# GpSimd takes the sum of token tiles 0 and 1 ahead of the second norm's power; three VectorE instructions change form

## The edit

GpSimd's order within an iteration changes: pair 0 (tiles 0 and 1) is added between the first half of the gathers and the power of the second norm. Pair 1 stays behind the low part of the keys. On VectorE, the scaling of the rows (`norm_apply`) becomes one tensor_tensor over 512 columns where it was two scalar_tensor_tensor over 256, and the low parts of the queries and of the activations (`query_lo`, `act_lo`) become tensor_tensor where they were scalar_tensor_tensor with a factor of 1.0. The one instruction of the scaling leaves one step fewer in the norm's chain of semaphores (6 for 7).

```diff
-        LN_STEPS, SOFT_STEPS, ADD_STEPS, SETUP_STEPS = 7, 7, 8, 11
+        LN_STEPS, SOFT_STEPS, ADD_STEPS, SETUP_STEPS = 6, 7, 8, 11
...
+            def key_remainder(eng, g):
+
+                eng.wait_ge(feature_hi_ready, 2 * g + 1)
+                G.tensor_tensor(key_lo[:, :], feature["k"][:, :], key_hi[:, :].bitcast(fp32), ALU.subtract)\
+                    .then_inc(feature_ready, 1)
...
                 if more:
                     gather(eng, i + 1, 0, i)
+                if ffn:
+                    add_pair(0)
                 if attend:
                     inverse_root(eng, 2, i - LAG_ATTEND)
                 if more:
                     gather(eng, i + 1, 1, i)
                 if runs(i, LAG_FEATURES):
-                    eng.wait_ge(feature_hi_ready, 2 * (i - LAG_FEATURES) + 1)
-                    G.tensor_tensor(key_lo[:, :], feature["k"][:, :], key_hi[:, :].bitcast(fp32), ALU.subtract)\
-                        .then_inc(feature_ready, 1)
-                if ffn:
-                    add_pair(0)
+                    key_remainder(eng, i - LAG_FEATURES)
+                if ffn:
                     add_pair(1)
                 if runs(i, LAG_CONV):
                     inverse_root(eng, 1, i)
...
-                V.scalar_tensor_tensor(query_lo[:, :], feature["q"][:, :], 1.0, query_hi[:, :].bitcast(fp32),
-                                       ALU.mult, ALU.subtract).then_inc(feature_ready, 1)
+                V.tensor_tensor(query_lo[:, :], feature["q"][:, :], query_hi[:, :].bitcast(fp32),
+                                ALU.subtract).then_inc(feature_ready, 1)
...
             def norm_apply(eng, s, g):
 
+                chain = Chain(eng, chain_ln[s], g, LN_STEPS, done=5)
                 eng.wait_ge(rstd_ready[s], g + 1)
-                for half in range(2):
-                    at = slice(half * GT // 2, (half + 1) * GT // 2)
-                    V.scalar_tensor_tensor(scaled[s][:, :, half, :], tiles_of(h_all, g)[:, at, :], 1.0,
-                                           over_last(rstd[s][:, at], D), ALU.mult, ALU.mult)\
-                        .then_inc(chain_ln[s], 1)
+                chain(V.tensor_tensor(scaled[s][:, :, :, :].rearrange("p s h d -> p h s d"),
+                                      tiles_of(h_all, g).rearrange("p (h s) d -> p h s d", h=2),
+                                      over_last(rstd[s][:, :], D).rearrange("p (h s) d -> p h s d", h=2), ALU.mult))
+                chain.end()
...
-                            V.scalar_tensor_tensor(act_part(act_lo, n), act_part(act, n), 1.0,
-                                                   act_part(act_hi, n).bitcast(fp32), ALU.mult, ALU.subtract)\
-                                .then_inc(split_ready, 1)
+                            V.tensor_tensor(act_part(act_lo, n), act_part(act, n), act_part(act_hi, n).bitcast(fp32),
+                                            ALU.subtract).then_inc(split_ready, 1)
```

More of the change, by code:

```diff
@@ L445, in inverse_root @@
                     .then_inc(rstd_ready[s], 1)
+            def key_remainder(eng, g):
+                eng.wait_ge(feature_hi_ready, 2 * g + 1)
+                G.tensor_tensor(key_lo[:, :], feature["k"][:, :], key_hi[:, :].bitcast(fp32), ALU.subtract)\
+                    .then_inc(feature_ready, 1)
             def body(eng, i):
-                attend, ffn, more = runs(i, LAG_ATTEND), runs(i, LAG_FFN), runs(i + 1, LAG_CONV)
+                conv, attend, ffn, more = (runs(j, lag) for j, lag in
+                                           ((i, LAG_CONV), (i, LAG_ATTEND), (i, LAG_FFN), (i + 1, LAG_CONV)))
                 g = i - LAG_FFN
```

## The program it belongs to

```python
offsets = jnp.arange(-4, 5)
idx = jnp.clip(x[..., None] + offsets, 0, 50256)
h = jnp.einsum('btkh,ohk->bto', emb[idx], W) + b            # nine embedding rows per token

def layernorm(x):                                           # mean, variance, power -1/2
    m, v = x.mean(-1, keepdims=True), x.var(-1, keepdims=True)
    return (x - m) / jnp.sqrt(v + 1e-5)

n = layernorm(h)                                            # the first norm
key_phase, query_phase = encode(n)                          # two tanh layers each, times pi
value = n @ vw.T + vb
mem_real = cumsum(cos(key_phase)[..., None] * value[:, :, None, :], axis=1)
mem_imag = cumsum(sin(key_phase)[..., None] * value[:, :, None, :], axis=1)
h = h + (mem_real * cos(query_phase)[..., None] + mem_imag * sin(query_phase)[..., None]).sum(2) / norm

n = layernorm(h)                                            # the second norm
H = gelu(n @ W1 + b1)                                       # 256 wide
probs = softmax(H @ Wg + bg)                                # 8 experts
e = argmax(probs)
out = h + probs[e] * (H @ Wd[e] + bd[e])
```

## The kernel as it stood

| what | before |
|---|---|
| time, median of 3 runs | 638.29 us (637.39 to 638.82) |
| profiled execution | 636.9 us, span 634.9 us |
| TensorE (PE) busy | 563.0 us, 89% |
| VectorE (DVE) busy | 480.4 us, 76% |
| GpSimd (POOL) busy | 406.1 us, 64% |
| ScalarE (ACT) busy | 344.7 us, 54% |
| from one first gather of an iteration to the next (`carrier` at 310.05 and 345.03 us) | 34.98 us |
| the three additions of one pair (L455, L457, L458), mean | 1306 + 768 + 493 ns |
| GpSimd's idle time before the power (L444), 32 times | 106.5 us, all released by VectorE's `variance` |
| `mean_square` (L733) on VectorE, second norm (at 315.34 us) and first norm (at 331.67 us) | 0.17 us and 1.12 us |
| end of the first half of the gathers (L428) in the same iteration | 315.56 us |

### Profiler output for the unedited kernel

The page is one execution under the profiler, slowest core; times in us unless marked ns, Lnnn a source line. Parts: engine busy times, 40 slices in busy tenths (PEclk is TensorE's granted clock), DMA queues, the critical chain, the costliest instruction groups (busy, mean ns, idle before and its releaser), DMA issues.

```text
span 634.9 us, 11637 instructions
## 1 busy us (share of the span) xinstructions
PE 563.0 (89%) x3690; PEld 380.3 (60%) x3690; DVE 480.4 (76%) x1001; ACT 344.7 (54%) x563; POOL 406.1 (64%) x435
## 2 busy tenths in 40 slices
PE   2876789999999999999999999999999999896875
PEld 2544557675656667676756566675767565563643
DVE  4035667797979888787979798887879797979662
ACT  1444476565756566565657565665656575543130
POOL 6560552967768595858677685958587764619437
PEclk9995989999999999999999999999999999989778
DMA  5740222232140313232321403132323200000000
GB/s 155 205 136 30 77 74 75 76 92 76 39 126 17 110 38 91 74 91 74 85 80 37 128 15 106 44 91 74 91 74 79 87 19 0 18 1 1 18 17 18
DMA packets 32891, 43.45 MB, mean 68 GB/s; under 512 B 24423, under 2 KB 24679, under 8 KB 32871
## 3 DMA queue, kind: packets, MB, share of 16 engines
q0 software_dynamic: 10240, 37.76, 20.5%
q1 hardware_dynamic: 22630, 5.43, 4.0%
HBM read 38.98 MB, written 4.19 MB: 68 GB/s over the span
## 4 chain that ended last, share of the span: by engine, by line
POOL 31%; PE 25%; issue 24%; ACT 8%; DVE 8%; DMA 1%; POOLq 1%; DVEq 1%
POOL window L428 14%; PE bank L1018 8%; POOL add L455 5%; PE bank L993 4%; POOL rstd L444 4%; DVE scaled L749 3%; POOL add L457 3%; ACT L586 3%; POOL key_lo L470 2%; PE bank L1141 2%; PE bank L1003 2%; PE bank L977 2%; POOL expert_out L458 2%; PE bank L969 2%; POOL carrier L425 1%
## 5 line engine op out<-in xcount | busy, mean ns | idle before, releaser
L428 POOL DMA_INDIRECT window<-in_emb,start x128 | 130.2, 1017 | 39.3 <-issue 36.9
L444 POOL TENSOR_TENSOR rstd<-variance,minus_half 128x8 f32<-128x8 f32 x32 | 54.2, 1693 | 106.5 <-DVE variance L742 106.5
L1018 PE MATMUL bank<-down_hi,act_hi 128*128 128x512 f32 x256 | 110.2, 431 | 4.6 <-DVE logits L868 3.4
L769 DVE TENSOR_TENSOR picked<-bank,weight 128x512 f32<-128x512 f32 x128 | 87.2, 690 | 30.7 <-PE bank L1018 26.9
L515 ACT ACTIVATE window_t<-bank 128x512 f32<-128x512 f32 (+1 forms) x156 | 87.5, 593 | 40.7 <-PE bank L993 40.6
L993 PE MATMUL bank<-ident,window 128*128 128x128 f32 (+1 forms) x640 | 97.3, 292 | 9.1 <-DVE picked L769 3.5
L1018 PE MATMUL bank<-down_lo,act_hi 128*128 128x512 f32 x256 | 104.6, 409 | 0.0
L1018 PE MATMUL bank<-down_hi,act_lo 128*128 128x512 f32 x256 | 104.1, 407 | 0.0
L455 POOL TENSOR_TENSOR add<-picked 128x512 f32<-128x512 f32 x64 | 83.6, 1306 | 11.6 <-DVE picked L769 11.5
L993 PEld LDWEIGHTS bank<-ident,window 128*128 128x128 f32 (+1 forms) x640 | 73.6, 149 | 28.2 <-issue 7.8
L1003 PE MATMUL bank<-window_t,conv_wt 128*64 128x512 f32 (+1 forms) x320 | 73.0, 602 | 1.5 <-ACT window_t L515 1.5
(11 more groups left out here) (159 smaller groups left out, 1065.6 us busy)
## 6 DMA issues: line engine op xcount, KB each, us to landing
out_h<-result SPq DMA_DIRECT2D x16, 256.0 KB
window<-in_emb,start POOLq DMA_INDIRECT x128, 3.9
picked<-in_wd SPq DMA_DIRECT2D x2, 256.0 KB
picked<-in_bd SPq DMA_DIRECT2D x16, 2.0 KB
picked<-in_conv_w SPq DMA_DIRECT2D x1, 144.0 KB
conv_wt<-in_conv_w SPq DMA_DIRECT2D x1, 128.0 KB
picked<-in_w SPq DMA_DIRECT2D x2, 64.0 KB
x_rows<-in_x SPq DMA_DIRECT2D x1, 64.0 KB, 1.9
```

The lines of the kernel that those rows point to most:

```text
L428: eng.indirect_dma_start(out=window[:, t, 0:WINDOW], out_offset=None, in_=emb, in_offset=bass.IndirectOffsetOnAxis(ap=start8[:, t:t + 1], ...
L444: G.tensor_tensor(rstd[s][:, :], variance[s][:, :], minus_half[:, :], ALU.pow)\
L769: V.tensor_tensor(picked[:, t, :].rearrange("p (e d) -> p e d", e=EXPERTS), bank[BANK_OF[job]][:, :].rearrange("p (e d) -> p e d", e=EXPERTS),
L1018: last = T.matmul(bank[b][:, :], a[:, k, cols], w[:, k, :], start=(k == 0 and n == 0), stop=(k == 1 and n == 2))
```

## Expected

The prediction took TensorE to bound the loop, at 34.98 us per iteration. A gain of 0.7 to 1.1 us in each of 13 full iterations, 9 to 14 us, led to 627.5 us, range 621 to 635.

## Measured

The kernel now needs 3.0% less time.

| what | before | after |
|---|---|---|
| time, median of 4 runs each | 638.56 us (637.39 to 638.92) | 619.10 us (617.29 to 621.13) |
| ratio, 95% interval | | 0.9699 (0.9664 to 0.9734) |
| profiled execution, its span | 636.9 us, 634.9 us | 621.13 us, 619.4 us |
| one iteration of the loop, from `result` to `result` on GpSimd, median of 11 | 34.98 us | 33.73 us |
| PE / DVE / ACT / POOL busy | 563.0 / 480.4 / 344.7 / 406.1 us | 560.3 / 474.1 / 344.1 / 412.1 us |

The kernel is 3.0% faster, 19.5 us by the medians. So 3.7 us of the difference of the medians lie in executions without a trace.

The account below looks back on a forecast made before the run.

Parts of the forecast that it names:

- the moved pair costs nothing: GpSimd, second norm: pair 0's additions, 2.6 us, fit into the 4.70 us wait for the variance; nothing behind expected to notice.
- The delay of the second norm's power: GpSimd, second norm: pair 0 ends near 320.4 and delays the power by 0.1 to 0.4 us.
- the first norm's power comes about 0.95 us earlier: First norm: without an addition beside the mean square (1.12 against 0.17 us), variance, power and last picked tile come 0.95 us earlier.
- the scaling: VectorE, behind the first norm's power: one instruction, stopped once instead of twice, gains some 0.4 us more.
- the sum: Whole loop: 0.7 to 1.1 us gained per iteration over 13 full iterations, 9 to 14 us, some turning into waits elsewhere.
- The first term: TensorE, first norm: can use the 1.1 us that it waits, 0.35 us for the last picked tile, 0.75 for scaled rows.
- The second term: End of the kernel: no gain of its own forecast; only the 13 full iterations were counted.

## Review

### Why the prediction was off: the place of the gain was right, its size too small

**The main cause.** TensorE no longer waits for what comes out of the first norm. The loop fell from 34.98 to 33.73 us, over 11 iterations 13.24 of the 15.5 us by which the two traces differ. An iteration can be cut at three starts (medians of nine iterations): from ScalarE's copy of `h_all` to the power it was 4.40 us and is 3.55 us, from the power to TensorE's transposes of the scaled rows 4.22 and 3.62 us, and from there to the next copy 26.35 and 26.54 us. So 0.85 us were gained ahead of the power, 0.60 us behind it, and 0.19 us were lost elsewhere. The gain ahead of the power is VectorE's mean square, which took 1.12 us beside an addition of GpSimd and takes 0.17 us now; the gain behind it is the scaling, 1.65 us in one instruction where two took 2.25 us.

Both parts of the change had a share in it. With pair 0 moved alone, the kernel took 626.3 us and the loop 34.06 us; with the scaling in one instruction alone, 628.4 us and 34.33 us; with the low parts as tensor_tensor alone, 637.1 us and 34.98 us. The kernel before took 637.6 us beside them. The ratios of the first two, 0.9811 and 0.9854, have the product 0.9668; the whole change has 0.9699 (0.9664 to 0.9734).

**Right for the loop: the moved pair costs nothing.** The prediction put it into GpSimd's wait of 4.70 us. With the pair left out of the kernel after altogether, the loop takes 33.75 us for 33.73 us. The delay of the second norm's power was mis-sized, 0.1 to 0.4 us forecast and 0.61 us measured (from the square sums' start to the power 1.77 us for 1.16 us): the pair holds the power 0.21 us in GpSimd's queue, and it stops the variance beside it, 0.57 for 0.17 us, which the prediction did not have. Nothing behind it in the loop noticed.

**Right, with a limit that it did not name: the first norm's power comes about 0.95 us earlier.** The prediction said that the additions stop VectorE's mean square, 1.12 for 0.17 us, and that this stop held the power. From the copy of `h_all` to the power it was 4.42 us in one iteration, with the pair moved alone 3.45 us, 0.97 us less. But taking away the stop alone isn't enough. With the square left out and the pair in its old place, the mean square took 0.16 us, yet the way to the power shrank only to 3.89 us and the loop took 34.48 us. The 0.44 us between went back to the pair that still stood there: some 0.24 us as a stop of the variance, the next instruction of the chain with two inputs (0.40 for 0.17 us), and 0.20 us as GpSimd's queue ahead of the power.

The Trainium skill, "SBUF — State Buffer", section "Who interferes with whom", says that a VectorE instruction with two inputs in SBUF contends with a GpSimd instruction that reads SBUF, and that tensor_reduce never does on trn2. The traces agree: the mean square with two inputs took 1.12 us beside an addition that had begun 0.20 us earlier, the tensor_reduce in its place 0.16 us beside one that had begun 0.22 us earlier.

**Mis-sized: the scaling.** The prediction gave the one instruction 0.4 us. From the power's start to TensorE's transposes of the scaled rows it was 4.22 us; with the scaling in one alone 3.61 us, 0.61 us less, and in the kernel after 3.62 us. The instruction itself took 1.65 us where the two took 2.25 us.

**The step that failed: the sum, and in it two terms.** The prediction took the gain per iteration as 0.7 to 1.1 us, capped by the two idle times of TensorE that it read, 0.35 and 0.75 us; its 627.5 us stand for 0.83 us in each of 13 iterations, and it put everything else, the end of the kernel too, at nothing.

The first term is the cap. Measured were 1.25 us per iteration, and the idle times were too small a measure of what their stretches could give. Before, then after (start us, length us):

```profile
334.29 0.65 PE L993 MATMUL bank<-ident,window 128*128 128x128 f32 x4
335.29 0.66 PE L993 MATMUL bank<-ident,window 128*128 128x128 f32 x4 [0.35 <-DVE picked L769]
335.87 0.50 PE L1095 MATMUL bank<-normed_hi,up_hi 64*128 64x512 f32 x2
...
337.40 0.66 PE L993 MATMUL bank<-ident,window 128*128 128x128 f32 x4
338.81 0.65 PE L969 MATMUL bank<-ident,scaled 128*128 128x128 f32 x4 [0.75 <-DVE scaled L749]
```

```profile
329.19 1.09 PE L998 MATMUL bank<-ident,window 128*128 128x128 f32 x8
330.21 0.51 PE L1100 MATMUL bank<-normed_hi,up_hi 64*128 64x512 f32 x2
...
331.75 0.66 PE L998 MATMUL bank<-ident,window 128*128 128x128 f32 x4
332.25 0.65 PE L974 MATMUL bank<-ident,scaled 128*128 128x128 f32 x4
```

From start to start, the first stretch fell from 1.58 to 1.02 us and the second from 1.41 to 0.50 us. That is 0.56 and 0.91 us where the rows listed 0.35 and 0.75 us of idle time. The other side is a loss of 0.19 us, which was forecast as a chance ("some of it will turn into waits elsewhere") and not sized. Together they make 1.28 us in this iteration, near the 1.25 us measured.

A third wait of TensorE, listed before and not after, was worth nothing. Between 135 and 500 us TensorE's waits before were these (us in total, times, longest),

```profile
PE bank L969 <- DVE scaled L749: 7.5, 10, 0.8
PE bank L993 <- DVE picked L769: 3.2, 10, 0.3
PE bank L977 <- ACT retrieved L502: 3.2, 10, 0.3
```

and after there is none in that list. But from the transposes of the scaled rows to those of `retrieved` it is 3.42 us in both kernels (303.82 to 307.24 us, 298.52 to 301.94 us), with the pair moved alone and with the scaling in one alone as well: ScalarE's work between the two, ahead of its copy of `retrieved`, did not get shorter. TensorE filled the 0.32 us with a longer retrieval (from the transposes to the gate 2.26 us for 2.03 us) and short gaps. Right behind, its products of the normed rows come 0.18 us later, at 4.18 us behind the transposes for 4.00 us. In the timeline they stand just behind the low part of these rows, which VectorE writes later because its two casts of the activations take 2.06 us for 1.53 us, beside an addition; no run tests this.

The parts don't add up, 0.91 and 0.65 us alone and 1.25 us together, because they share a gain. The scaling in one alone already shortened the way from the copy of `h_all` to the power by 0.28 us: it moved the mean square ahead of the addition that had stopped it. And the kernel after has no more to win in this place: with the scaled rows made 1 us earlier still, by a wait on GpSimd, the loop went only from 33.73 to 33.63 us.

The second term is the end of the kernel. The last four intervals between results took 109.80 us for 113.76 us, 3.96 us less. With the scaling in one instruction alone they took 109.60 us, with the pair moved alone 113.46 us and with the low parts alone 113.68 us, so this part goes with the scaling. The granted clock doesn't explain it: from the twelfth result to the end it was 0.91 both with the pair moved alone and in the kernel after, with TensorE busy 91.92 and 91.32 us, and the second is 3.68 us shorter. Which of the instructions there give the gain is open.

In the traces, 0.83 us over the eleven intervals would be 9.1 us where the loop gave 13.24 us, and the end gave 3.96 us where the prediction had at most its two further iterations, 1.7 us.

**Not in the traces.** The medians differ by 19.5 us, the spans of the two profiled executions by 15.5 us. The runs of the kernel after reach from 617.29 to 621.13 us, the profiled one was the slowest, and the faster ones had the higher granted clock (0.974 for 0.963). Whether the change makes the higher clock more frequent isn't shown.

### What to carry to other kernels

Where two engines meet in an instruction, look for both prices of the neighbour: the stop that it causes by running beside, and the place that it takes in the queue ahead. Taking away one stop alone was worth 0.53 of 0.97 us, as the next instruction of the chain was stopped in its place and the queue held the rest. Before capping a gain by the waits of the engine that binds, measure its stretches from start to start and not by the idle time listed, and ask of each wait what it hangs on: the one for `retrieved` vanished from the list without giving any time. Once that engine finds its inputs ready, further repairs of the same chain are worth next to nothing. Cost the drain behind a loop by itself.

### What the runs showed of the hardware

- An instruction of 8 elements per partition with two inputs in SBUF took 1.12 us instead of 0.17 us beside a GpSimd addition that began 0.20 us ahead of it (331.47 and 331.67 us); when it began 0.02 us ahead of the addition (328.49 and 328.51 us) it took 0.17 us. So a small shift of phase, made by an edit elsewhere, switched a stop of 0.95 us off. With the scaling in one instruction alone, and no other edit, the way from the copy of `h_all` to the power fell from 4.42 to 4.14 us; most of the 0.95 us was lost again, as the variance then took 0.55 us for 0.17 us and the power waited behind the additions.
- scalar_tensor_tensor and tensor_tensor with two inputs in SBUF behaved alike: with the one in place of the other in the low parts, the time kept to within 0.2% (ratio 0.9980 to 1.0015). By the timelines, what shortened the scaling was one instruction for two, and so one stop for two, and not the form: beside the additions it was 1.65 us for 2.25 us, and at the second norm, with no addition beside it, 0.68 us for 0.75 us. That was not run by itself.
- With GpSimd held back until the rows were written, the same scaling took 0.69 us, where it took 1.65 us beside the addition.
